# Moving the token reloads inside the first pass of an LRU + MLP kernel, and identity products ahead of the first tokens

### What does this kernel compute?

```python
def reference(x, nu_log, theta_log, B_re, B_im, C_re, C_im, D, gamma_log, W1, b1, W2, b2):
    # x: (8, 8192, 1024) float32, one batch entry a core
    xn = layernorm(x)                                     # no scale, no shift
    Lambda = exp(-exp(nu_log) + 1j * exp(theta_log))
    Bu = einsum('ph,blh->blp', (B_re + 1j*B_im) * exp(gamma_log)[:, None], xn)
    xs = scan over l of  xs[l] = Lambda * xs[l-1] + Bu[l]
    s = einsum('hp,blp->blh', C_re + 1j*C_im, xs).real + D * xn
    g = silu(relu(xn @ W1 + b1) @ W2 + b2)                # W1 1024x4096, W2 4096x1024
    return x + s * g
```

### What was edited?

At the start, TensorE multiplies the 128 x 128 identity by itself 230 times, into a bank that is not in use, before it waits for the normalized tokens. GpSimd's cast of chunk 1 waits until block 1 of x of step 1 has landed. In the first pass, `x2` moves: blocks 0 and 1 lie over `xT` (free after the last W1 chunk), blocks 2 and 3 over `pq` (free after the last `state`), and they are loaded around chunks 15 and 17 in place of chunk 21. The reloads of x of steps 0 and 1 are issued in four portions of two blocks around chunks 19 to 22, each when the part of `h1B` above it has been read, in place of all at chunk 22. The transposes of step 2 move from chunk 23 to chunk 22 and wait for all four blocks. ScalarE and VectorE do normalization of step 2 (and VectorE the first `skip`s) between the two halves of the gates.

```diff
-    x2 = sb_over("x2", [128, TB * H], F32, "h1", 8192)
+    x2 = sb_over("x2", [128, 2 * H], F32, "xT")
@@
+    def x2_at(tb):
+        return (x2, x2, pq, pq)[tb][:, tb % 2 * H:(tb % 2 + 1) * H]
@@ sync_program
-                eng.wait_ge(a_norm, TB * k + tb + 1)
+                eng.wait_ge(a_norm, TB * k + (TB if k == 2 else tb + 1))
@@
-            if c == 21:
-                eng.wait_ge(t_w2, 12)
-                for tb in range(TB):
-                    eng.dma_start(x2[:, tb * H:(tb + 1) * H], x_rows(2, tb)).then_inc(d_x2, 16)
+            if c == 15:
+                eng.wait_ge(t_w1, 64)
+                for tb in range(2):
+                    eng.dma_start(x2_at(tb), x_rows(2, tb)).then_inc(d_x2, 16)
+            if c == 17:
+                eng.wait_ge(v_xs, 16)
+                for tb in range(2, TB):
+                    eng.dma_start(x2_at(tb), x_rows(2, tb)).then_inc(d_x2, 16)
+            if 19 <= c <= 22:
+                eng.wait_ge(*consumed(c - 3))
+                j = (c - 19) // 2
+                for tb in (2 * (c - 19) % 4, 2 * (c - 19) % 4 + 1):
+                    eng.dma_start(xt[j][:, tb * H:(tb + 1) * H], x_rows(j, tb)
+                                  ).then_inc(d_again[j], 16)
             if c == 22:
-                eng.wait_ge(t_w2, 16)
-                for j in range(2):
-                    for tb in range(TB):
-                        eng.dma_start(xt[j][:, tb * H:(tb + 1) * H], x_rows(j, tb)
-                                      ).then_inc(d_again[j], 16)
-            if c == 23:
                 transpose(2)
@@ gpsimd_program
+            if n == 1:
+                eng.wait_ge(d_x0[TB + 1], 16)
@@ tensor_program
+        def run_in():
+            for j in range(230):
+                eng.matmul(bk(3)[:, 0:128], ident[:, :], ident[:, :], start=True, stop=True)
+
         eng.wait_ge(v_tab, 1)
+        run_in()
         eng.wait_ge(a_norm, TB)
@@ scalar_program
-        for h in range(2):
-            for j in range(2):
-                gate_two(j, h)
+        gate_two(0, 0)
+        gate_two(1, 0)
         ln_root(2)
         norm(2)
+        gate_two(0, 1)
+        gate_two(1, 1)
@@ vector_program, first_pass
-            for h in range(2):
-                for j in range(2):
-                    for tb in range(TB):
-                        gate_in_two(j, h, tb)
+            for j in range(2):
+                for tb in range(TB):
+                    gate_in_two(j, 0, tb)
             ln_stats(2)
+            ln_finish(2)
+            eng.wait_ge(a_norm, 3 * TB)
             eng.wait_ge(d_again[0], 16 * TB)
             for tb in range(TB):
                 t = skip(0, 0, tb)
-            ln_finish(2)
-            eng.wait_ge(*t)
+            eng.wait_ge(*t)
+            for j in range(2):
+                for tb in range(TB):
+                    gate_in_two(j, 1, tb)
             eng.wait_ge(d_again[1], 16 * TB)
```

More of the change, by code:

```diff
@@ L546, in norm @@
                 eng.wait_ge(d_xT, 16 * TB * (k - 2))
-            src = x2 if k == 2 else xt[k % 2]
             for tb in range(TB):
                 o = 8 * (k % 3) + tb
-                eng.activation(xn[:, tb * H:(tb + 1) * H], src[:, tb * H:(tb + 1) * H],
+                src = x2_at(tb) if k == 2 else xt[k % 2][:, tb * H:(tb + 1) * H]
+                eng.activation(xn[:, tb * H:(tb + 1) * H], src,
                                AF.Identity, scale=lnp[:, o:o + 1], bias=lnp[:, o + 4:o + 5]
@@ L699, in ln_stats @@
                 eng.wait_ge(*x_landed(k))
-            src = x2 if k == 2 else xt[k % 2]
             for tb in range(TB):
+                src = x2_at(tb) if k == 2 else xt[k % 2][:, tb * H:(tb + 1) * H]
                 for j in range(2):
                     done = mark(eng.bn_stats(st[:, tb * 12 + 6 * j:tb * 12 + 6 * j + 6],
-                                             src[:, tb * H + 512 * j:tb * H + 512 * j + 512]))
+                                             src[:, 512 * j:512 * j + 512]))
             o = 8 * (k % 3)
```

### What did one profiled run look like?

How to read it: one execution, slowest core, us unless ns; L and a number is a source line. 1 busy time by engine, 2 the same in 40 slices (tenths; PEclk the granted TensorE clock), 3 DMA queues, 4 the chain that set the end, 5 groups by cost and what they waited for, 6 DMA issues and landing times.

```text
span 2715.4 us, 33715 instructions; the slowest of 8 cores (2710.4 to 2715.4 us)
## 1 busy us (share of the span) xinstructions
PE 2663.9 (98%) x12352; PEld 1208.0 (44%) x12352; DVE 1841.4 (68%) x2565; ACT 702.4 (26%) x907; POOL 15.1 (1%) x33
## 2 busy tenths in 40 slices
PE   5999979999999999999999999999999999999999
PEld 2444434444444444444444444444444444444444
DVE  6996179486593857939488493874938669395783
ACT  5331013133131322313223131231313213132220
POOL 0000000000000000000000000000000000000000
PEclk9999999999999999999999999999999999999999
DMA  6766768464555555446554564545546555465542
GB/s 164 178 158 152 193 186 291 152 217 172 199 182 161 210 168 204 179 145 222 176 194 178 162 218 164 202 171 182 205 144 216 176 195 186 155 215 174 185 155 93
DMA packets 135906, 494.01 MB, mean 182 GB/s; under 512 B 67776, under 2 KB 67776, under 8 KB 86720
## 3 DMA queue, kind: packets, MB, share of 16 engines
q1 hardware_dynamic: 131712, 465.61, 49.7%
q0 software_dynamic: 3888, 26.22, 5.6%
q10 hardware_dynamic: 144, 0.03, 0.0%
HBM read 443.58 MB, written 58.72 MB: 185 GB/s over the span
## 4 chain that ended last, share of the span: by engine, by line
PE 96%; DMA 2%; DVE 1%; issue 0%; SPq 0%; ACT 0%; DVEq 0%; ACTq 0%; POOLq 0%
PE PS L485 28%; PE PS L498 28%; PE PS L513 14%; PE PS L470 14%; PE PS L392 4%; PE PS L371 4%; DMA xt<-x 2%; PE PS L357 2%; PE PS L410 1%; DMA ring<-w 0%; DVE pq L892 0%; DVE pq L895 0%; DVE xt L897 0%; SPq L259 0%; PE PS L339 0%
## 5 line engine op out<-in xcount | busy, mean ns | idle before, releaser
L485 PE MATMUL PS<-xT,ring 128*128 128x512 bf16 x3584 | 782.7, 379 | 0.0
L498 PE MATMUL PS<-ring,h 128*128 128x512 bf16 x3584 | 775.8, 379 | 0.0
L485 PEld LDWEIGHTS PS<-xT,ring 128*128 128x128 bf16 x3584 | 350.7, 98 | 422.9
L498 PEld LDWEIGHTS PS<-ring,h 128*128 128x128 bf16 x3584 | 350.7, 98 | 422.9
L603 ACT ACTIVATE h<-PS,par_s 128x512 bf16<-128x512 f32 x448 | 308.7, 689 | 437.9 <-PE PS L485 437.9
L470 PE MATMUL PS<-xT,ring 128*128 128x512 bf16 x1792 | 395.9, 379 | 0.0
L892 DVE SCALAR_TENSOR_TENSOR pq<-pq,lnp,PS 128x512 f32<-128x512 f32 x100 | 74.4, 744 | 459.3 <-PE PS L513 455.0
L842 DVE TENSOR_TENSOR_SCAN yy<-ab,carry,pq 128x512 f32<-128x512 f32 x256 | 314.1, 1269 | 0.0
L470 PEld LDWEIGHTS PS<-xT,ring 128*128 128x128 bf16 x1792 | 175.6, 98 | 211.2
L596 ACT ACTIVATE xn<-PS,ab 128x1024 bf16<-128x1024 f32 x112 | 125.0, 1116 | 454.7 <-PE PS L470 443.6
L610 ACT ACTIVATE gg<-gg 128x512 f32<-128x512 f32 x112 | 69.1, 629 | 639.2 <-DVE gg L879 639.0
(11 more groups left out here) (117 smaller groups left out, 1416.0 us busy)
## 6 DMA issues: line engine op xcount, KB each, us to landing
ring<-wb SPq DMA_DIRECT2D x336, 1024.0 KB, 4.9
xt<-x SPq DMA_DIRECT2D x72, 512.0 KB, 6.0
out<-xt SPq DMA_DIRECT2D x60, 512.0 KB, 7.9
wb<-ring SPq DMA_DIRECT2D x24, 1024.0 KB, 4.4
ring<-w POOLq DMA_DIRECT2D x23, 1024.0 KB, 9.5
x<-x SPq DMA_DIRECT2D x4, 512.0 KB, 7.7
out<-xt SPq DMA_DIRECT2D x8, 256.0 KB, 2.0
ring<-w POOLq DMA_DIRECT2D x2, 512.0 KB, 9.0
```

Source lines behind the costliest of these rows:

```text
L485: inst = eng.matmul(bk(4 + mi % 4), w[:, o:o + 128], xT[:, kc * N:(kc + 1) * N], start=(kc == 0), stop=(kc == CH - 1))
L498: inst = eng.matmul(bk(i - q + tb), h1[:, o:o + 128], w[:, kl * 512:(kl + 1) * 512], start=(q == 0 and kl == 0), stop=(q == 3 and kl == 7) ...
```

### How fast was the old version?

| what | value |
|---|---|
| measured time, median of 3 runs | 2717.24 us (2717.01 to 2717.39) |
| the profiled execution: its own time | 2716.41 us |
| its span, slowest core (all: 2710.4 to 2715.4) | 2715.4 us |
| TensorE busy | 2663.9 us, 98% of the span |
| VectorE busy / ScalarE busy | 68% / 26% |
| TensorE busy 360 to 380 us / 400 to 420 us | 13.29 us / 20.00 us |
| granted clock of TensorE, 28 to 34 / 34 to 40 / 42 to 46 / 48 to 50 us | 1.00 / 0.50 / 1.00 / 0.50 |
| granted clock of TensorE, 348 to 354 / 356 to 360 us | 0.51 and 0.50 / 1.00 |
| 128 matmuls of the C weights, a later pass (L513) | 27.63 us |
| 16 transposing matmuls of 128 columns (L339), at 47.90 / at 52.20 us | 1.86 us / 0.89 us |
| landing of half a chunk of B (issued 9.71) | 17.24 us |
| idle of VectorE for the reloaded x of step 0 | 18.48 us, until 345.82 |
| landing of the last reloaded x of step 1 (issued from 317.35) | about 350.8 us |
| `combine` and `skip` of one block and half of the columns | 3.2 us |
| one `state` of VectorE (8 channels groups x 2 steps) | 10.2 us, the last ends at 246.2 |

### What did the forecast say?

The prediction took TensorE, busy 98% of the span, to bound the kernel. It summed 17.4 us from the C chunks and 6.8 from the start to 24.2 us saved, so 2693.0 us, range 2688.5 to 2700.

### What happened to the run time?

The kernel now needs 0.76% less time.

| what | before | after |
|---|---|---|
| measured time, median | 2717.31 us (2717.01 to 2717.82) | 2695.93 us |
| ratio of the times | 1 | 0.9924, 95% interval 0.9906 to 0.9941 |
| the same two kernels in a second series | 2716.68 us (2715.84 to 2717.20) | 2694.78 us (2693.66 to 2696.42); ratio 0.992, interval 0.9903 to 0.9938 |
| TensorE busy, in the profiled executions | 2663.9 us, 98% | 2663.8 us, 99% |
| C chunks on the slowest core, first product of the second half to the first of the next pass | 45.0 us | 30.4 us |

The kernel became 21.4 us faster in the first series and 21.9 us in the second (2716.68 - 2694.78). Some executions fall in a slower state of the chip, as the first profiled one of the kernel after did (2999.28 us at a granted clock of 0.89), so every time in this document is the median of the executions outside it.

A forecast was written before the change was run, and what follows sets the result against it.

The forecast's parts named there:

- count of TensorE's waits: Whole kernel: TensorE waits only five times, for 46.8 us, all inside the first 375 us.
- The C chunks: Second half of the C chunks, first pass: 45.0 us falls to 27.63 as x reloads earlier, saving 17.4 us.
- Little slack: Combines in the C chunks: the last operand comes at about 356 us and TensorE wants it at 357.
- The start: Start of the kernel: x of step 1 by 28 us, normalizations 5.3 us earlier, clock kept up; together about 6.8 us.
- near 34, just in time: Start of the kernel: the held-back weights of chunk 1 should land near 34 us, without making TensorE wait.
- A shorter gap also keeps the clock up: Transposes at the start: a shorter idle gap of TensorE keeps its clock up, saving 1 to 2 us.
- The 230 identity products: Start: some 15 us of products end before the 20.3 us wait does; their gain vanishes in the wait for ScalarE.
- The other side: Start and C chunks: products at 0.116 us each delay everything 8.4 us, C wait remains: 2725.6 us; chance of slower 0.02.

### Why was the prediction right?

The prediction was 2693.0 us, 24.2 us less than before; measured were 2695.9 in one series and 2694.8 in another, 21.4 and 21.9 us less. The main cause of the measured gain is the early reload of x of steps 0 and 1 in the first pass. Before, the reload was issued after the last W2 chunk and landed at 350.8 us; TensorE stood 15.0 us for the combine (VectorE's step that makes the output and frees TensorE's banks) and ran on at half clock for a while. With the reload alone put back to its old place (and VectorE's first skips with it) the kernel took 2708.1 us, 13.3 us more than with the whole change, and the combine wait was 12.0 us again. The prediction's count of TensorE's waits was off and harmless: it says five, but five is the number of rows; they are eleven waits, seven of them for the combine, 46.8 us in all.

- **The C chunks: forecast 17.4 us, measured 16.65.** The forecast gave back all that the stretch from the first product of the second half to the next pass had above 27.63 us, because the reload would land before the combine needs it. With the C part of the change alone (chunk 1 not held back, no identity products) the kernel took 2700.03 us against 2716.68. Mechanism and size were right. On core 5 that stretch went from 45.0 to 27.6 us, the whole 17.4; core 0, the slowest then, kept 1.8 us of waiting and went from 44.3 to 29.8. With the whole change 1.9 us of waiting are left on the slowest core, and 0.6 for chunk 23.
- **What was left of the combine wait.** The forecast had the reload land at 328 us, 4.6 us before the products of the first combine at 332.6. Measured on the slowest core: landed at 329.6, combine begun at 329.8, products ready at 327.4. The 332.6 is where the kernel before has it (330.92 and 1.73 of products), not moved by the 5 us that the start gives. The last portion did not leave as much earlier: its buffer was free at 311.9, when the W2 products ended, and it left at 315.2. SyncE had stood for the cast of chunk 21, whose write-back is ahead of it in the queue. SyncE's wait between 296 and 320 us: us in total, times, longest.

```profile
SPq L228 <- DMA ring<-w: 14.7, 1, 14.7
```

  Those 3.3 us are more than the 2.4 by which the combine was late. That the order of these two makes what is left is an estimate from the rows; no run turned them round. "Little slack" was the right warning: eight units (combine and skip of one block and half of the columns) of 3.2 us each, against 1.73 us of TensorE for one, leave about 1 us at the last of them even when the first is in time.
- **The start: forecast 6.8 us, measured 5.25.** This is the term that was mis-sized. The forecast had x of step 1 by 28 us, and the statistics running through: so it was, block 1 began at 31.79 us in place of 37.86. But it had chunk 1 "near 34, just in time". The cast, issued at 25.10, landed at 37.53 after 12.4 us, and TensorE waited 5.9 us for it, where it had waited 5.8 and 5.5 for ScalarE and x. No row behind the forecast shows a cast issued into this traffic; before, chunks 0, 1 and 2 landed at 20.8, 28.5 and 37.5 us, but all three were queued long ahead. In flight beside chunk 1 were x of step 1's last blocks, the write-back of chunk 0 and the cast of chunk 2, issued right behind it; the x had landed by 28 us and the write-back by 31.5, so for its last 6 us it shared the engines with the other cast alone. Between 31 and 37.5 us the casts kept the engines busy for all of the time and landed 151 GB/s; at that rate one chunk with nothing beside it takes about 7 us, an estimate, and about as much as the forecast left for it. Which of the others made it 12.4 us was not tried. The chain changed its holder from x to the weights, and the gain was cut there.
- **The clock at the start.** "A shorter gap also keeps the clock up", 1 to 2 us, was half right. The transposes of step 1 took 1.06 us in place of 1.86, but the clock fell in the new gap in front of the products ahead of them:

```profile
34.00:36.00 2.00, 0.00 (x0) 0.00 (x0) 1.52 (x4) 1.38 (x3) 0.00 (x0) 1.00 0.88 156
36.00:38.00 2.00, 0.22 (x1) 0.14 (x2) 1.29 (x7) 0.81 (x3) 0.00 (x0) 0.74 1.11 160
38.00:40.00 2.00, 1.78 (x5) 0.72 (x5) 1.06 (x5) 1.86 (x3) 0.00 (x0) 0.50 1.10 123
...
44.00:46.00 2.00, 2.00 (x23) 1.41 (x22) 1.79 (x9) 1.56 (x4) 0.00 (x0) 1.00 0.93 373
```

  These are stretches of the kernel after, the granted clock is the third number from the end: TensorE had no work from 31.9 to 37.8 us, the clock falls to 0.50, and 16 products take about 6.6 us, where 16 of the 128 products in 27.63 us take 3.5. Before, these 16 took 5.6 us, and the transposes and 8 products behind them 4.5 in place of 3.0 now. Together about 0.5 us came of the 1 to 2, an estimate from rows of two different cores. The trace shows the clock at 1.00 at 34 us, at 0.50 at 38, after these 5.9 us without work, and at 1.00 again at 44.
- **The 230 identity products: forecast 0, measured 0.** Without them the kernel took 2694.92 us, with them 2694.78. They took 14.9 us, about 15 as forecast, and what they could give lay in front of a wait. On five of the eight cores they gave the first stage about 1 us (6.4 us against 7.1 to 8.1 without them), as forecast; that on the other three, the slowest among them, the clock would fall in the middle of the transposes and make it 8.4 to 9.3 us was not forecast.
- **The other side**, 2725.6 us (230 products at the slow rate, ending at 28.7, with the wait for the combine left), did not come: they ran at full speed from about 6 us on, 148 of them in the 8 us from 8 to 16, 0.054 us each.

What the casts took of the DMA engines beside x is in the queues of the first 60 us of the kernel before: packets, MB, share of the engines' time.

```profile
q0 software_dynamic: 576, 3.15, 34.1%
q1 hardware_dynamic: 1584, 7.34, 33.7%
```

The casts (q0) took as much engine time as all else (q1) for less than half of the megabytes, 10.8 against 4.6 points for each MB. Block 1 of x of step 1 took 20.1 us behind three queued casts and 7.1 us beside the rest of one. The traces show the two durations, not how the engines divided their time between the queues; why casts slow x so much is not shown.

### What carries over to other kernels?

When a transfer is the last to end a wait, look first for the moment from which its buffer is free, and issue it in portions from then on: here two reloads of 2 MB each, in four portions as the W2 chunks were done with, took 13.3 us from the path with no byte less moved. Look too at what stands ahead of a portion in the queue that issues it. Holding one transfer back to let another pass moved the wait here to the one held back (5.9 us for chunk 1), so size both landings under the traffic that will then be in flight, not from rows in which they were queued ahead. Filling an idle stretch of TensorE to keep its clock is worth nothing when the work behind it ends ahead of another wait, as here (2694.92 us without the products, 2694.78 with them). Look too at the idle time left between the filling and that work: in the kernel after the three cores where it was 2.1 us or more lost the clock in the middle of the work, the five where it was 1.8 us or less kept 1.00.

### What was not expected of the hardware?

The same transposes by DMA took very different times. The four of step 2 on the slowest core, before and after: the issuing instruction's min/median/max ns, first and last start, and below it the time from issue to landing.

```profile
L241 SPq DMA_TRANSPOSE xT<-xn x4: 1259/1306/1319, 350.4 to 354.6; - x4
...
DMA to landing us min/median/max: 3.2/3.6/4.2
```

```profile
L247 SPq DMA_TRANSPOSE xT<-xn x4: 4623/7924/17968, 316.4 to 347.8; - x4
...
DMA to landing us min/median/max: 10.1/23.6/31.2
```

And with the transposes behind the reload:

```profile
L247 SPq DMA_TRANSPOSE xT<-xn x4: 1262/1537/6518, 329.0 to 338.8; - x4
...
DMA to landing us min/median/max: 3.3/6.5/9.5
```

The same four transposes took 3.6, 23.6 and 6.5 us each in the median. These are the slowest cores, and the middle one is the extreme: over the eight cores the medians are 3.5 to 4.6 us before, 4.8 to 23.6 after, and 5.4 to 7.0 behind the reload. In the extreme case SyncE's queue was occupied with issuing them for 38.7 us, from 316.4 to 355.2, and the write-back of chunk 22 had to wait behind them; between 328 and 356 us the DMA engines were busy for much of the time and moved only 13 to 143 GB/s, in stretches of 4 us. It cost at most the 0.64 us that TensorE waited for chunk 23 on this core, since the next pass needs the result only at 369.9. Which of the transfers beside them does it was not tried.

Granted clock: on the slowest core the 230 small products ran at full speed from about 6 us on. From 2 to 4 us only 18 of them ran, 0.10 us each, at a recorded clock of 1.00. After a gap of 2.1 us and a burst of 16 transposes with short waits behind it the clock fell to 0.50 at 20 us, while core 6, with a gap of 1.8 us and the same work behind it, kept 1.00. In the kernel without the products the record shows 1.00 through this stage, although its transposes ran at the slow rate (1.86 us for 16, against 1.05 at full speed on core 5 of the kernel after). So at the start of these executions the recorded clock of 1.00 doesn't say that the products are fast.
